# Graph attention on eight cores: two adjacency conversions and two joins moved into VectorE's wait for the last scores

**Trace summary.** How to read it: one execution, slowest core, us unless ns; L and a number is a source line. 1 busy time by engine, 2 the same in 40 slices (tenths; PEclk the granted TensorE clock), 3 DMA queues, 4 the chain that set the end, 5 groups by cost and what they waited for, 6 DMA issues and landing times. The chain is left out here.

```text
span 444.6 us, 13434 instructions; the slowest of 8 cores (441.4 to 444.6 us)
## 1 busy us (share of the span) xinstructions
PE 405.7 (91%) x5570; PEld 331.0 (74%) x5570; DVE 416.6 (94%) x718; ACT 348.8 (78%) x522; POOL 26.1 (6%) x33
## 2 busy tenths in 40 slices
PE   2979999999999969999999999999999999999920
PEld 0435444444444669999999999999999999999910
DVE  3988999899997989999999999999999999999993
ACT  4154544678876559999999999999999999999721
POOL 0000000000000000020020020011011011003000
PEclk9969999999999998999999999999999999999975
DMA  7958899989995452311271211202202202100012
GB/s 209 310 158 233 267 312 305 294 268 311 307 319 151 158 100 58 62 27 25 62 155 40 61 20 33 63 8 44 62 6 47 62 2 51 26 3 2 3 71 76
DMA packets 47825, 53.04 MB, mean 119 GB/s; under 512 B 32992, under 2 KB 33040, under 8 KB 47760
## 3 DMA queue, kind: packets, MB, share of 16 engines
q1 hardware_dynamic: 47760, 52.13, 41.4%
HBM read 44.14 MB, written 7.99 MB: 117 GB/s over the span
## 5 line engine op out<-in xcount | busy, mean ns | idle before, releaser
L440 ACT ACTIVATE sign<-s_b,s2p 128x768 int8<-128x768 f32 x294 | 250.0, 920 | 5.4 <-DVE pos L603 5.3
L961 PE MATMUL psum<-ring,pos 128*128 128x130 f16 x2304 | 163.8, 220 | 7.6 <-issue 4.0
L961 PE MATMUL psum<-vn,neg 128*128 128x130 f16 x2304 | 162.5, 220 | 0.0
L961 PEld LDWEIGHTS psum<-ring,pos 128*128 128x128 fp8e4 x2304 | 139.9, 97 | 10.0 <-issue 9.2
L927 PE MATMUL psum<-w_hl,ring 128*128 128x512 f16 x576 | 135.7, 388 | 8.6 <-ACT w_hl L476 8.5
L961 PEld LDWEIGHTS psum<-vn,neg 128*128 128x128 fp8e4 x2304 | 138.8, 98 | 0.0
L927 PEld LDWEIGHTS psum<-w_hl,ring 128*128 128x128 f16 x576 | 54.0, 99 | 70.1 <-ACT ring L402 8.5
L603 DVE SCALAR_TENSOR_TENSOR pos<-sign,near 128x768 uint32<-128x768 uint32 x96 | 91.3, 951 | 0.7 <-ACT sign L440 0.7
L422 ACT ACTIVATE vn<-big 128x520 f16<-128x520 f32 x48 | 31.0, 646 | 37.6 <-DVE big L566 37.6
L584 DVE TENSOR_SCALAR sign<-s_b,s2p 128x768 uint8<-128x768 f32 x90 | 55.6, 618 | 0.0
L616 DVE TENSOR_SCALAR neg<-pos 128x1536 uint32<-128x1536 uint32 x46 | 43.8, 952 | 0.1
(11 more groups left out here) (76 smaller groups left out, 161.2 us busy)
## 6 DMA issues: line engine op xcount, KB each, us to landing
vn<-in_x_c SPq DMA_DIRECT2D x24, 512.0 KB, 7.5
work<-in_adj_t SPq DMA_DIRECT2D x20, 384.0 KB, 7.1
adj_more<-in_adj_t SPq DMA_DIRECT2D x18, 384.0 KB, 8.1
weighed_rows<-big SPq DMA_DIRECT2D x24, 260.0 KB, 7.2
big<-weighed_rows SPq DMA_DIRECT2D x24, 260.0 KB, 4.2
s_b<-in_adj_t SPq DMA_DIRECT2D x10, 384.0 KB, 7.8
s_b<-s_rows SPq DMA_DIRECT2D x8, 384.0 KB, 4.3
vn<-in_x_own SPq DMA_DIRECT2D x6, 256.0 KB, 5.7
```

The source lines that it names most:

```text
L440: last = nc.scalar.activation(sign[:, s % SIGNS, t, :], s1_b[:, h % 2, :], ACT.Sign, bias=s2p[:, 0, g * G + t, h:h + 1])
L961: last = nc.tensor.matmul(acc_of(h, j, side), mask[:, s % RING, t, j * P:(j + 1) * P].bitcast(f8), values, start=first and j == rows[0], s ...
```

**Old kernel.**

| | us |
|---|---|
| median of 3 timed runs | 449.34 (449.09 to 450.26) |
| the profiled execution, its own time | 446.39 |
| its span, slowest core (cores 441.4 to 444.6) | 444.6 |
| VectorE busy | 416.6 (94%) |
| TensorE matmul busy | 405.7 (91%) |
| ScalarE busy | 348.8 (78%) |

**Task.**

```python
h = jnp.einsum('ni,hif->hnf', x, W)
s1 = jnp.einsum('hnf,hf->hn', h, a1)
s2 = jnp.einsum('hnf,hf->hn', h, a2)
scores = jax.nn.leaky_relu(s1[:, :, None] + s2[:, None, :], negative_slope=0.2)
scores = jnp.where(adj[None] > 0, scores, NEG_BIG)
att = jax.nn.softmax(scores, axis=-1)
out = elu(transpose(jnp.einsum('hnm,hmf->hnf', att, h)))
return layernorm(x + out, axis=-1)
```

**Patch.** Units 0 and 1 get space of their own in `adj_more`, which holds adjacency tiles until the last is converted, instead of a slot of `big`. The conversion of the last two adjacency tiles and the joins of units 0 and 1 are put ahead of the read of the last scores. The loads of the last three adjacency tiles go out ahead of six spills instead of between them. The pos mask of step 4 is put ahead of the weighing of unit 3, and the low part of unit 3 behind step 5's neg masks.

```diff
+            FIRST = 2
             def unit_big(u):
+                if u < FIRST:
+                    return adj_more[:, u, 0:UT * F1].rearrange("p (t f) -> p t f", f=F1)
                 return big[:, unit_slot(u)].rearrange("p (t f) -> p t f", f=F1)
...
                 for m in range(bytes_made(TPC * (CHUNKS - 1)), MT):
-                    for n in range(2):
-                        spill(late)
-                        late += 1
                     load_adj(m)
...
                     if u >= BIGS:
                         dve.wait_ge(vp_ready, u - BIGS + 1)
-                    else:
+                    if u < FIRST:
+                        dve.wait_ge(near_ready, MT)
+                    elif u < BIGS + FIRST:
                         dve.wait_ge(spilled[unit_slot(u)], 16 * spills_of(unit_slot(u), MT))
-                        dve.wait_ge(vn_low, MT - BIGS + u + 1)
+                        dve.wait_ge(vn_low, MT - BIGS + unit_slot(u) + 1)
...
+                for m in range(bytes_made(MT - 1), MT):
+                    to_bytes(m)
+                for u in range(FIRST):
+                    join(u)
                 read_s(GROUPS - 1)
...
                 low_neg(MT - 5)
-                join(0)
                 dve.wait_ge(exps_done, 2)
                 weigh_pos(0)
...
                 low_neg(MT - 2)
-                join(1)
                 low_neg(MT - 1)
                 weigh_pos(1)
                 signs(RING)
                 low_pos(1)
                 join(2)
                 weigh_pos(2)
-                weigh_pos(3)
-                low_pos(2)
-                low_pos(3)
                 for s in range(RING, STEPS):
                     pos_mask(s)
+                    if s == RING:
+                        weigh_pos(3)
+                        low_pos(2)
                     if h >= 1 and g == GATHER_AT:
                         gather(h - 1)
-                    for m in range(min(bytes_made(MT - 1) + 2 * (s - RING), MT), min(bytes_made(MT - 1) + 2 * (s - RING + 1), MT)):
-                        to_bytes(m)
...
                     if s % UPS == UPS - 1:
                         neg_masks(s)
+                    if s == RING + 1:
+                        low_pos(3)
```

**Estimate beforehand.** VectorE, which hardly rests, was taken as the bound, with ScalarE almost as full. 2.3 us off its path plus 0.4 of a load wait gave about 2.7 us; the end moves 2.4 to 2.7, to 446.8 us (446.0 to 448.1).

**Outcome.** Change in run time: -0.41%.

The changed kernel takes 447.63 us (median of 21 runs) against 449.09 us (21 runs). Three runs of it and one of the kernel before were in a slower state, at 468 us and more, and such runs are left out of every ratio and mean here. The ratio without them is 0.9959, with a 95% interval of 0.9947 to 0.9971: 1.8 us less, with 1.3 to 2.4 as bounds. Its profiled execution took 447.75 us, with a span of 446.0 us on the slowest core, core 5 (all cores 439.2 to 446.0).

The account below looks back on a forecast made before the run.

Parts of the forecast that it names:

- The work fits into the wait for the last scores: Before the last scores: two conversions at 0.47 us and two joins at about 0.61, 2.2 us, fit VectorE's 2.61 us wait.
- The feared way to slower: Last adjacency tile landing late before the scores: VectorE some 3 us late, time about 451 us; slower given 0.04.
- 2.3 us leave VectorE's list: Between last scores and steady loop: first join with gap 0.8 us, second 0.6, two conversions 0.94 leave VectorE's path.
- Another 0.4 us from the wait for unit 3's load: Step 4's pos mask ahead of unit 3 fills most of a 0.83 us wait; 0.4 us of it counted.
- ScalarE follows 2.4 us sooner, with 3.6 us of slack: At loop start, ScalarE's signs move from 162.47 to near 160.1 us; its 3.6 us of pos mask waits are slack.
- TensorE's gap alone buys nothing: Ahead of the loop, TensorE's 3.39 us gap should shrink below 1 us, gaining nothing alone, as TensorE is not last.

**Why the prediction held, and where its sum was off.**

The prediction was 446.8 us with a range of 446.0 to 448.1, faster. Measured were 447.63 us and a gain of 1.8 us (1.3 to 2.4) where 2.4 to 2.7 had been forecast: the direction held and the time fell into the range, but the gain is below the forecast one and two of the steps did not hold.

**The main cause.** The gain is that ScalarE and VectorE both enter the steady loop earlier. Counted from the read of the last scores, ScalarE's first sign of the loop moved from 18.14 to 16.00 us and VectorE's list got 2.34 us shorter; the last sign came 2.16 us sooner (269.72 to 267.56; medians of the cores without a late load). Before the change the two engines were tied, so that it takes both halves: with the order around step 4 alone ScalarE started 0.92 us sooner and the last sign came 0.23 us sooner; with the moved joins and conversions alone VectorE was 2.14 us ahead and the last sign came 1.14 us sooner. Together they bring more than their sum.

**The work fits into the wait for the last scores: held.** Two conversions and two joins, counted as 2.2 us, took the wait from 2.61 us to 0.26. The feared way to slower, the last adjacency tile landing too late, did not come about: its load went out 14.8 us ahead of the scores.

**2.3 us leave VectorE's list: held, at 2.34 us, with some luck in the parts.** With the joins and conversions moved alone the list got 2.14 us shorter. The second join, counted as 0.6 us, brought 0.4: without it two low parts of the negative values stand back to back, and from the start of the first to the next instruction they take 1.42 us (156.97 to 158.39 on core 5 of after), twice 0.71 where one took 0.61. The missing 0.2 us came from the order around step 4, which shortened the list by 0.20 us by itself and had been counted for something else.

```profile
156.97 1.50 DVE L572 SCALAR_TENSOR_TENSOR vn<-vn,big 128x520 f16<-128x520 f16 x2
158.39 0.69 DVE L641 SCALAR_TENSOR_TENSOR adj_more<-adj_more,e_pos 128x520 f32<-128x520 f32 x1
```

With the two conversions put back at step 4 the last sign came 0.73 us later, of 0.93 us that VectorE's masks came later: what stands on that list is paid, but for 0.20 us.

**Another 0.4 us from the wait for unit 3's load: failed.** The pos mask of step 4, put ahead of unit 3, was to fill part of a wait of 0.83 us. That wait stood on core 1 alone, the slowest core of the profile, and on none of the other seven, so there was nothing to fill there. After the change two cores wait 0.27 and 0.40 us for the load of unit 4, which VectorE now reaches sooner, and a third waits 0.25 us for that of unit 3.

**ScalarE follows 2.4 us sooner, with 3.6 us of slack: failed in both numbers.** It followed 2.14 us sooner on the undisturbed cores; the 2.4 had been worked out from core 1 again, where the late load held the signs back too and where they start 3.06 us sooner after the change. And the slack, ScalarE's waits for pos masks, was a total over the whole loop. ScalarE's timeline of before shows where it lies (core 4, the first lines with a wait behind its first signs):

```profile
162.16 2.59 ACT L440 ACTIVATE sign<-s_b,s2p 128x768 int8<-128x768 f32 x3 [1.70 <-DVE pos L603]
...
228.69 2.59 ACT L440 ACTIVATE sign<-s_b,s2p 128x768 int8<-128x768 f32 x3 [0.39 <-DVE pos L603]
232.02 5.07 ACT L440 ACTIVATE sign<-s_b,s2p 128x768 int8<-128x768 f32 x6 [0.20 <-DVE pos L603]
```

The twelve waits are pairs of 0.39 and 0.20 us, one pair each 33.7 us, where VectorE gathers a head's sums; the first pair is at 228 us. In the 66 us ahead of it no wait of ScalarE shows. The windows of after, core 5, show the same (length, busy us and instructions of PE, PEld, DVE, ACT, POOL, granted clock, DMA share, GB/s):

```profile
164.00:194.00 30.00, 29.47 (x514) 29.07 (x512) 29.87 (x46) 30.00 (x40) 0.00 (x0) 1.00 0.24 56
194.00:224.00 30.00, 28.83 (x506) 28.57 (x503) 29.96 (x46) 29.90 (x40) 2.59 (x2) 1.00 0.20 42
224.00:284.00 60.00, 58.66 (x1024) 58.13 (x1022) 59.93 (x93) 58.80 (x75) 6.40 (x6) 1.00 0.30 63
```

ScalarE, the fourth engine, is busy 30.00 and 29.90 of 30 us and only later 58.80 of 60. So it sets the end of the changed kernel by its start: from there to its last sign it took 251.58 us before and takes as long after (16.00 + 251.58 = 267.58, measured 267.56), while VectorE's list, by its own time from the first neg masks to the last sign, would have let the end come at 267.38. The forecast that VectorE's gain passes through ScalarE's slack was a wrong reading. It cost 0.2 us here, and cost 1.0 where only the joins and conversions were moved (267.58 by VectorE's list, 268.58 measured). The Trainium skill, "Perfetto Trace Analysis", section Optimization Strategy, says that the most contended engine can change from one regime of a kernel to the next and that gaps are to be sought within the regime at hand. This trace agrees: over the span ScalarE is busy 78% and VectorE 94%, in the first 60 us of the loop they are as good as equal (59.90 and 59.83 us).

**TensorE's gap alone buys nothing: held for the change, but not in general.** The gap shrank to 0.3 to 0.8 us. That the gap alone does not set the end, two kernels show: with the joins and conversions moved alone it was 1.15 us and the last sign came at 268.58 us, with the whole change but the conversions left at step 4 it was longer, 1.28 us, and the last sign came sooner, at 268.29. But with the earlier adjacency loads alone, three cores had a gap of 3.0 to 3.2 us, TensorE then ran at a granted clock of 0.50, VectorE waited 0.67 us for it, and the last sign came 1.5 to 1.7 us late, some 0.95 us more than the late load of unit 3 on these cores accounts for. On core 1 of the kernel before, VectorE did not wait for TensorE behind a gap of 3.39 us: the granted clock was back at 1.00 from 170 to 173 us, where those three cores had 0.73 to 0.81 (the first line is core 1 of before, the second core 0 with the earlier loads alone; columns as above).

```profile
170.00:173.00 3.00, 3.00 (x57) 3.00 (x55) 3.00 (x6) 3.00 (x5) 0.00 (x0) 1.00 0.45 93
...
170.00:173.00 3.00, 3.00 (x42) 3.00 (x41) 2.33 (x4) 3.00 (x5) 0.00 (x0) 0.75 0.49 83
```

**What stays open.** By the traces 2.16 us are gained at the last sign and 0.25 us behind it, which nobody had forecast: 2.4 us in all, the upper end of the timed interval. Part of the difference to the timed 1.8 us lies on one die: over the runs of the changed kernel cores 4 to 7 took 443.7 us on average and cores 0 to 3 442.3, while in the four kernels that have only parts of the change the two dies lay within 0.5 us of each other. Three of those four load adjacency in the new order, and two of them make the joins early as well, so this does not follow from the moves as such; its cause was not found. Late loads of units cost little on average: they were seen on nine of 32 traced cores in the four kernels with the earlier adjacency loads and on one of 16 in the two with the old order, but with the earlier loads alone, three late cores in its trace, the mean span over ten runs was only 0.1 us above that of before, with 0.3 us either way as bounds. Whether the new order makes them late is not settled.

**What to carry to other kernels.**

When two engines feed each other through small buffers, add up each one's path from the change to the end separately and take the later; a gain on one is worth what the other follows. The sums hold only while no third engine makes either wait: on the three cores where VectorE waited for TensorE the end came almost 1 us behind them. Look at where in time an engine's waits lie before calling their total slack: waits that begin later than the stretch in question cannot absorb anything there. And read a wait on all cores before pricing it, since the profile's page is that of the slowest core, which may be slowest because of that wait.

**What was not expected of the hardware.**

The part behind the last sign got 0.25 us shorter (25.17 to 24.92 us), with nothing changed there. It is one wait of VectorE for which the profile shows no other engine. The same instructions on core 4, before and after:

```profile
426.74 1.30 DVE L699 SCALAR_TENSOR_TENSOR vn<-vn 128x320 f32<-128x320 f32 x3 [0.28 <-issue]
...
424.76 1.30 DVE L701 SCALAR_TENSOR_TENSOR vn<-vn 128x320 f32<-128x320 f32 x3
```

The tail is 25.2 us in the three kernels whose joins stand where they stood before (before, the earlier loads alone, the step 4 part alone) and 24.9 us in the three with joins ahead of the last scores. So it goes with the moved joins, or with what was moved along with them (their new space and the changed waits); what makes the wait was not tried.

A gap of TensorE of the same length can have a price or none: behind 2.46 us of gap the first twelve matmuls took 1.33 us on core 4 of before, and behind 2.47 us 0.85 us on core 3, the same work.
